# Matrix product of a two-layer kernel's last layers divided between its two PSUM banks at column 512 of 648 instead of 384

### Which function is being tuned?

```python
def _L1_cond_ref(x, language_ids, W, Wr, A, B):      # 512 -> 512, 8 experts, rank 16
    base = jnp.einsum('btd,od->bto', x, W)
    gates = ...                                      # softmax over the two best of x @ Wr.T + bias
    h = jnp.einsum('btd,erd->bter', x, A)
    lora_out = jnp.einsum('bter,bte,eor->bto', h, gates, B)
    return base + SCALING * lora_out

def _L1_ffn_ref(x, W_base, b_base, W_router, A, B):  # 512 -> 512, 8 experts, rank 16
    base = xf @ W_base.T + b_base
    logits = xf @ W_router.T
    w = ...                                          # gates, as above
    h = jnp.einsum('td,erd->ter', xf, A)
    lora = jnp.einsum('ter,te,eor->to', h, w, B) * SCALING
    return (base + lora).reshape(bs, seq, -1)

x = x + _L1_ffn_ref(_L1_cond_ref(x, ...), ...)
```

### What does the change do?

The 648 columns are divided at 512 instead of 384. The order of the columns in `l1_v` changes with it: base matrix (512), adapter matrix (128), router (8), where before the adapter matrix stood between the two halves of the base matrix. So one bank takes the base matrix, the other the adapter matrix and the router. The copies out of the banks follow: three of them for every tile, not four, one of them of a whole bank. The numbers of matmuls and of weight loads and the values that are computed stay the same. The lines of the product itself (L1437 and L1438) are unchanged; they use `CUT`.

```diff
-CUT = 3 * P
+CUT = D
@@ copy_z
                 if m < KD:
-                    upper, lower = ((A11, A21), (A12, A22))[m // 2]
-                    high(MSF[:, upper, m % 2, :], one[:, 0:QT])
-                    high(A2F[:, m, :], one[:, QT:CUT])
-                    high(MSF[:, lower, m % 2, :], two[:, 0:QT])
-                    high(WrF[:, m, :], two[:, QT:QT + E]).then_inc(z_copied, 1)
+                    blocks = MSF[:, A11:A21 + 1:A21 - A11, m % 2, :] if m < 2 else MSF[:, A12:A22 + 1, m % 2, :]
+                    high(blocks, one[:, :].rearrange("p (u n) -> p u n", u=2))
+                    high(A2F[:, m, :], two[:, 0:P])
+                    high(WrF[:, m, :], two[:, P:P + E]).then_inc(z_copied, 1)
                 else:
-                    high(N1F[:, 0:CUT], one[:, 0:CUT])
-                    high(N1F[:, CUT:SN], two[:, 0:QT])
-                    high(RB[:, :], two[:, QT:QT + E]).then_inc(z_copied, 1)
+                    high(N1F[:, 0:CUT], one[:, :])
+                    high(N1F[:, CUT:SN], two[:, 0:P])
+                    high(RB[:, :], two[:, P:P + E]).then_inc(z_copied, 1)
@@ second_of
-                product(HID[2 + h][:, :], N1H[:, QT:CUT], N1L[:, QT:CUT], GHH[h][:, :], GHL[h][:, :], False, True).then_inc(hid_done, 1)
+                product(HID[2 + h][:, :], N1H[:, CUT:SN], N1L[:, CUT:SN], GHH[h][:, :], GHL[h][:, :], False, True).then_inc(hid_done, 1)
@@ last_first
-                m = slice(o * P + (o // 2) * P, o * P + (o // 2) * P + P)
+                m = slice(o * P, (o + 1) * P)
@@ the host's order of the columns
-    l1_v = np.concatenate([base[:, :, 0:QT], tiles(a["L1_ffn_A"].reshape(E * RANK, D)), base[:, :, QT:D], tiles(a["L1_ffn_W_router"]),
+    l1_v = np.concatenate([base, tiles(a["L1_ffn_A"].reshape(E * RANK, D)), tiles(a["L1_ffn_W_router"]),
                            np.zeros((P, KD, VN - ZN), np.float32)], 2).reshape(P, -1)
```

### What does the profiler show before the change?

The page is one execution under the profiler, slowest core; times in us unless marked ns, Lnnn a source line. Parts: engine busy times, 40 slices in busy tenths (PEclk is TensorE's granted clock), DMA queues, the critical chain, the costliest instruction groups (busy, mean ns, idle before and its releaser), DMA issues.

```text
span 301.8 us, 4224 instructions
## 1 busy us (share of the span) xinstructions
PE 296.7 (98%) x1388; PEld 244.6 (81%) x1388; DVE 205.6 (68%) x396; ACT 151.3 (50%) x271; POOL 8.6 (3%) x21
## 2 busy tenths in 40 slices
PE   8999999999999999999999999999999999999995
PEld 6788887888888888888888878888889986888784
DVE  1579899736666575857646467865677959738764
ACT  4479958515455666455455355734614765122210
POOL 1400000000000000000000000000000000000000
PEclk9999999999999999999999999999999999999999
DMA  6836523441332304031012665500000000000016
GB/s 163 265 108 172 163 59 123 93 122 51 90 92 48 124 17 127 14 123 35 18 37 72 211 273 208 209 3 2 0 0 2 0 1 2 0 0 0 1 38 242
DMA packets 13575, 24.97 MB, mean 83 GB/s; under 512 B 2994, under 2 KB 6466, under 8 KB 13170
## 3 DMA queue, kind: packets, MB, share of 16 engines
q1 hardware_dynamic: 12722, 22.37, 23.3%
q0 software_dynamic: 832, 2.34, 3.0%
HBM read 21.42 MB, written 2.10 MB: 78 GB/s over the span
## 4 chain that ended last, share of the span: by engine, by line
PE 87%; DMA 4%; DVE 3%; ACT 2%; issue 1%; SPq 1%; POOL 0%; ACTq 0%
PE bank L1195 24%; PE bank L1196 23%; PE bank L1197 23%; DMA XF<-in_x 4%; PE bank L1437 4%; PE bank L1215 3%; PE bank L1438 2%; PE bank L1268 2%; PE bank L1267 2%; DVE act L840 1%; PE bank L1209 1%; PE bank L1449 1%; PE bank L1210 1%; PE bank L1450 1%; PE bank L1289 1%
## 5 line engine op out<-in xcount | busy, mean ns | idle before, releaser
L1195 PE MATMUL bank<-PH,WSH 128*128 128x512 f32 x88 | 34.7, 395 | 0.3 <-ACT bank L384 0.2
L1196 PE MATMUL bank<-PL,WSH 128*128 128x512 f32 x88 | 34.5, 392 | 0.0
L1197 PE MATMUL bank<-PH,WSL 128*128 128x512 f32 x88 | 34.3, 390 | 0.0
L1195 PE MATMUL bank<-TXH,WSH 128*128 128x512 f32 x64 | 25.0, 391 | 0.0
L1196 PE MATMUL bank<-TXL,WSH 128*128 128x512 f32 x64 | 25.0, 391 | 0.0
L1197 PE MATMUL bank<-TXH,WSL 128*128 128x512 f32 x64 | 24.9, 389 | 0.0
L1195 PEld LDWEIGHTS bank<-PH,WSH 128*128 128x128 f32 x88 | 16.6, 188 | 4.0 <-ACT bank L384 0.6
L1197 PEld LDWEIGHTS bank<-PH,WSL 128*128 128x128 f32 x88 | 16.5, 188 | 3.6
L447 ACT ACTIVATE sil<-bank 128x512 f32<-128x512 f32 x22 | 12.8, 594 | 12.1 <-PE bank L1215 12.1
L1196 PEld LDWEIGHTS bank<-PL,WSH 128*128 128x128 f32 x88 | 16.6, 188 | 2.7
L384 ACT ACTIVATE PH<-XF 128x512 fp32r<-128x512 f32 x16 | 9.3, 624 | 18.3 <-PE bank L1197 11.6
(11 more groups left out here) (235 smaller groups left out, 758.8 us busy)
## 6 DMA issues: line engine op xcount, KB each, us to landing
wd_raw<-in_w_dn SPq DMA_DIRECT2D x22, 256.0 KB, 2.9
w_raw<-in_w_gu SPq DMA_DIRECT2D x9, 512.0 KB, 3.5
out_t<-XF SPq DMA_DIRECT2D x8, 256.0 KB, 2.2
v_raw<-in_l_v SPq DMA_DIRECT2D x1, 1792.0 KB, 7.1
s_raw<-in_l_s SPq DMA_DIRECT2D x1, 1536.0 KB, 6.5
b_raw<-in_b_gu SPq DMA_DIRECT2D x88, 16.0 KB, 1.7
BGU<-BGU POOLq DMA_DIRECT2D x9, 128.0 KB, 2.2
XF<-in_x SPq DMA_DIRECT2D x4, 256.0 KB, 5.5
```

What stands on the lines that cost most here:

```text
L1195: nc.tensor.matmul(bank, wh, mh, start=start, stop=False, skip_group_check=True)
L1196: nc.tensor.matmul(bank, wh, ml, start=False, stop=False, skip_group_check=True)
L1197: return nc.tensor.matmul(bank, wl, mh, start=False, stop=stop, skip_group_check=True)
```

### What were the times without the change?

| | |
|---|---|
| time, median of 3 runs | 302.99 us (302.44 to 303.61) |
| profiled execution, its own time | 303.66 us |
| its span in the trace | 301.8 us |
| busy: PE, PEld, DVE, ACT | 296.7, 244.6, 205.6, 151.3 us |
| share of the chain that ended last: PE | 87% |
| the same: L1437 (first bank of the product), L1438 (second bank) | 4%, 2% |
| granted TensorE clock | 1.00 |
| stretch 228.40 to 247.10 us (the five products): busy PE, DVE, ACT | 18.70, 14.87, 12.68 of 18.70 us |

### What was expected?

The prediction took TensorE to bound the kernel where the change acts: a pair rising to 0.455 us adds 60 x 0.148 = 8.9 us, all on the path, giving 312 us, range 303.8 to 313.5.

### Faster or slower?

The edit cost 0.69% of the run time.

The change makes the kernel slower by 0.7%: 304.79 us (median of 6 runs, 304.62 to 305.92) against 302.73 us (6 runs, 302.41 to 303.61), a ratio of 1.0069 with a 95% interval of 1.0054 to 1.0083. The loss is clear of the noise, but under the 2% from which two times are called different here. The profiled execution of the changed kernel took 305.92 us, the slowest of the six; its span is 304.1 us.

What follows compares the result with a forecast made beforehand.

Steps and rivals of the forecast that it cites:

- TensorE bounds the stage: Five products: matmuls run without a gap at full granted clock, 60 pairs taking 18.4 us; any added time is on the path.
- One copy out of the banks fewer in a tile buys nothing: ScalarE's copies: it waited 2.78 us before the fourth tile's, and they end over 2 us before the routers want them.
- The price of the 136-column piece: Second matmul of each pair: the open term, put at 0.23 us in the likeliest case, making the pair 0.455 us.
- likeliest case: In the 60 pairs, 136 columns stream slower than one a cycle, costing 0.23 us: 8.9 us more, 312 us.
- The estimate by rows in the same text: In the pairs, an unhidden weight load of 0.10 to 0.12 us: pair 0.33 to 0.35, 1.2 to 2.6 more, about 304.9 us.
- The other side: In the pairs, 136 columns stream at full rate, load hidden, 0.07 us: pair 0.30, time 302.5 us, unchanged; chance of same 0.22.

### Why was the prediction wrong in size?

**The main cause.** Each of the five products (together: the stage) walks through twelve pairs, two matmuls with the same weights, one into each bank. Every matmul loads its own 128 weight columns, and such a load takes 0.113 us. It runs while the matmul ahead of it streams. Before, the second piece of each pair streamed 264 columns, 0.12 us, and about hid the load of the next wide matmul; now it streams 136 columns in 0.06 us, and the wide matmul waits for the other 0.05. The 128 columns that moved over lengthen the wide piece by what they stream and shorten the pair's other piece by almost nothing: the pair went from 0.306 to 0.339 us, and 60 pairs make the 1.96 us by which the stage grew, out of 2.06 us by which the kernel did. With the weight load ahead of 40 of the 60 wide matmuls halved (the low terms of 64 output rows left out) and every column still streamed, the stage fell from 20.34 to 18.75 us and the kernel took 302.86 us, the time of the kernel before; with 200 columns in the second piece in place of 136, or with 8 (the adapter matrix left out), it took 304.97 and 304.61 us, the time of the changed kernel. One thing stays open: the pair of before, at 0.306 us, was itself 0.02 us above what 648 columns take at the rate of a whole bank (an estimate from its 0.227 us).

**TensorE bounds the stage, and all of a longer product reaches the end: right.** The matmuls stand in a row without a gap at a granted clock of 1.00, the upper of its two levels (2.4 GHz), and what comes after the stage takes 54.8 us before and after.

**One copy out of the banks fewer in a tile buys nothing: right.** The three copies of a tile take 0.83 us, four took 0.90, and ScalarE waited 3.25 us for the fourth tile's product anyway.

**The price of the 136-column piece: wrong, and with it the sum.** The prediction's likeliest case was that so few columns stream slower than one a cycle and cost as much as a whole bank, 0.23 us, 8.9 us in all, 312 us. The piece costs 0.113 us of the pair, the time of the next weight load, 2.0 us in all, and the kernel takes 304.79 us. No row spoke for the slow streaming; it was put ahead of an estimate that the rows did carry. The trace of the changed kernel shows the narrow piece pass in 0.06 us, which is its 136 columns at the rate of the wide ones. The range of 303.8 to 313.5 us held the time only because it was stretched to hold both cases. Slower, to which the prediction gave 0.75, was right in direction; but a loss of 0.7% is under 2% and so counts as the same, which had 0.22.

**The estimate by rows in the same text, about 304.9 us, named the right mechanism but read its price a little low.** It took 0.79 / 8 = 0.10 us from eight matmuls of 8 columns with full weights, and covered the rest by going up to the 0.12 us of 264 columns. The wait for the eighth load is not in those 0.79 us but in the row behind them, where a wide matmul steps by 0.34 us instead of 0.23: (0.79 + 0.34 - 0.23) / 8 = 0.113. With that the sum is 60 x (0.227 + 0.113) = 20.4 us against 18.4, and the stage measured 20.34. That 304.9 comes within 0.1 us of the median is in part luck: it is the middle between a price that is too low and one that is too high.

**The other side, that 136 columns stream at the rate of the wide ones with the load hidden, 302.5 us: right on the rate, wrong on the load.** It is what the pair would cost if only columns counted. The run with half-sized loads came close to it in the 40 pairs concerned, at 0.30 us.

The Trainium skill, TensorE: Matmul & The Clock Gate, section LDWEIGHTS, says that a load takes its weight columns divided by 1.2, in ns. An estimate by it is 107 ns for 128 columns and 53 ns for 64. The traces agree within some 6 ns for 128 columns, with 0.113 us; for 64 they show 0.06 us at most. The Trainium skill's page TensorE: Matmul & The Clock Gate, section Back-to-back issue gap, says that the spacing of matmuls in a stream is set by load and matmul both, about 81 ns at 128 columns and 131 ns at 512. The first part is what the runs show; its figures are not what this kernel has, 0.113 us for the narrow piece and 0.227 us for a whole bank, and the measurement decides. The Trainium skill's FP8 and Floating Point Precision, TensorE Precision Notes, has four passes for true FP32. The narrow fp32r matmul of this kernel does not take them: 136 columns four times at 0.44 ns each would be 0.24 us, and it steps by 0.06.

### What carries over to other kernels?

In this kernel a matmul that streams for less time than the next weight load takes costs that load, not its columns: 8, 136 and 200 columns all cost the same 0.11 to 0.12 us of a pair. So divide a width that doesn't fit one bank so that each piece streams at least as long as a load (here 264 columns at 0.12 us about did, 200 at 0.09 did not), not into one full bank and a rest; of the splits with longer pieces only 384 and 264 was run. And read such a wait in the row behind the short matmul: the trace books it to the next one, whose mean stands above that of its own shape elsewhere (442 against 394 ns).

### What did the runs show of the hardware that was not expected?

A matmul of 136 fp32r columns streams at the full rate, in 0.06 us, as those of 200 (0.09 us) do. With loads of 64 weight columns the next load starts after 0.06 us, where behind those of 128 it takes 0.11. And a wide matmul whose 512 columns alone step by 0.23 us steps by up to 0.34 us without a single column more, when 8 columns are all that stands ahead of it.
